# First expert layer of a mixture-of-experts block as seven half-block products instead of eight, on one core of a Trainium2

## The chip, the cores and the metric

The kernel runs as one launch on one core of a Trainium2 chip. The metric is the device time of the launch in microseconds. The run before the change took 3153.5 us in the median of three runs (3152.42 to 3153.73). The engines are named as the profile names them: PE is the matrix engine (TensorE) and PEld its weight loads, DVE the vector engine, ACT the scalar engine, POOL GpSimd, SP the engine that starts most transfers.

## The reference, cut to what matters

The program computes three phases in a row: a conditioning phase (`cond_phase`), linear attention with an adapter and a router (`attention_phase`), and a mixture of experts (`expert_phase`). Only the last is touched. It is, for each of 8 experts:

```python
xe = jnp.where(valid[..., None], xf[tok_idx], 0.0)
h = jax.nn.gelu(jnp.einsum('ech,ehf->ecf', xe, w1), approximate=True)
ye = jnp.einsum('ecf,efh->ech', h, w2)
```

`h` (the token width) is 512, `f` (the hidden width) is 2048, and an expert has 1024 token slots, in two groups of 512. The rows of `ye`, times the router's share, are added to the output at their token's row.

## The kernel before, in words

`expert_phase` makes 16 passes: 8 experts times two groups of 512 tokens. `k` is 0 for an expert's first group and 1 for its second. Pass 0 and pass 15 are written out, and a hardware loop of seven rounds runs two passes each (k=1 of one expert, then k=0 of the next).

The hidden width is cut into FC = 16 chunks of 128. For chunk `f`, `tensor_pass` (L1894) makes the first layer's product: four slices of the contraction, each in the three half-precision products of `PASSES` (high by high, high by low, low by high, which stand in for fp32), so 12 matmuls of 128x128 by 128x512 into one PSUM bank (helper `three_passes`, L86). Then `y_block` (L1884) makes the second layer for the chunk two back: 4 row blocks of tokens by 3 matmuls, again 12 of 512 columns, into four banks that gather over the whole pass. ACT applies the GELU to each chunk (L1927), DVE splits it into a high and a low half (L1952, L1954).

At chunks 8 to 11 PE also turns the next pass's gathered tokens (`x_transposes`, L1881, four 128x128 fp32 transposes per group); ACT and DVE write their halves to `xt` (L1913, L1918). The weights of the next expert come in 512 KB pieces by `load_expert` into four staging slots; ACT writes the high halves (`split_hi`, L1862 and L1863), DVE the low ones (`split_lo`, L1867 and L1869). `chunk_at` says in which chunk of which pass a piece is converted: in pass 0 beside its own products, afterwards 12 pieces from chunk 4 on in a k=1 pass and 4 in the first chunks of the k=0 pass. After a pass DVE scales the four row blocks of results with the router's share into `ys` (`y_evacuate`, L1943), and POOL adds them to the output with indirect transfers (L1991).

All order is fixed by hand: every engine walks its own list, and `wait(engine, signal, pass, n)` holds it until a semaphore has been raised n times in that pass.

Of the kernel before, what the change touches and what calls it, by code (L numbers as in the profile page):

```python
# [14 lines left out]
P = 128  # L15
# [1761 lines left out]
def expert_phase(nc, table, tokens, slots, weights, out):  # L1777
# [3 lines left out]

    EXPERTS, FC, Q = 8, 16, 4
    _, AT = constant_tables()
    PASSES_ALL = 2 * EXPERTS
    with ExitStack() as ctx, Semaphores(nc) as semaphores:
# [6 lines left out]
        bank = [ctx.enter_context(nc.psum_tensor(f"e_bank{i}", [P, 512], F32)) for i in range(8)]  # L1792
        ident = sb("ident", [P, P])
        slot_sb = sb("slot_sb", [P, Q, 2, EXPERTS, 2], I32)
        stage = sb("stage", [P, 4, 2 * E])
        w1 = sb("w1", [P, FC, CH, 2, P], F16)
        w2 = sb("w2", [P, FC, 2, E], F16)
        take = sb("take", [P, 2, Q], I32)
# [3 lines left out]
        xt = sb("xt", [P, 2, CH, 2, E], F16)  # L1802
# [7 lines left out]
        w_hi, w_lo = sem("w_hi", FC), sem("w_lo", FC)  # L1810
# [3 lines left out]
        x_tr, h_mm, y_mm = sem("x_tr", Q), sem("h_mm", FC), sem("y_mm", FC)  # L1814
        x_hi, gelu_done = sem("x_hi", Q), sem("gelu_done", FC)
        x_lo, h_hi, h_lo = sem("x_lo", Q), sem("h_hi", FC), sem("h_lo", FC)
        y_done = sem("y_done", Q)

        def back(p, f, n):

            if f >= n:
                return p, f - n
            return None if isinstance(p, int) and p == 0 else (p - 1, f - n + FC)

        def run(eng, one):


# [6 lines left out]
        def is_last(p):  # L1834
            return isinstance(p, int) and p == PASSES_ALL - 1

        def following(p, e, k):
            return (p + 1, e, 1) if k == 0 else (p + 1, e + 1, 0)


        def load_expert(sp, e):
            for c in range(FC):
                if c >= 4:
                    wait(sp, w_lo, e, c - 3)
                elif not (isinstance(e, int) and e == 0):
# [12 lines left out]
        def split_hi(act, e, c, readers):
            wait(act, stage_in[c % 4], e, c // 4 + 1)
# [13 lines left out]
        def x_transposes(pe, p, k, q):  # L1873
# [4 lines left out]
            elif not (isinstance(p, int) and p == 0):  # L1878
                wait(pe, x_lo, p - 1, Q - 1 + q)
# [238 lines left out]
```

## Time and profile before

| | |
|---|---|
| median of three runs | 3153.5 us |
| profiled execution: its own time | 3150.67 us |
| its span, first to last instruction | 3148.9 us |
| mean granted clock of PE | 0.977 |
| expert phase, first matmul of a first layer | at 1768.28 us of the span |
| last matmuls of the expert phase issued from | 3123.73 us |

The profile is one execution. Its own time is 1.8 us more than its span and 2.8 us less than the median. In listings of instructions in order of time, a row is a start, a length, an engine, a source line, the output and input tiles with their shapes, and a count when like instructions are merged. PE's matmuls overlap: the last one of a block ends about 0.16 us after the next block may start, so blocks are measured from start to start.

### The profile page before, as it was taken

Reading aid. Unit: us, or ns where it says so; the run is one execution under the profiler, and the core shown is the slowest. Engines: PE = TensorE matmul, PEld = TensorE weight load, DVE = VectorE, ACT = ScalarE, POOL = GpSimd, SP = SyncE. Lnnn points to the kernel's source line nnn. Section 1 sums busy time; section 2 is a strip of 40 time slices with the busy share of each in tenths; the row PEclk is TensorE's granted clock in tenths of the full one; section 3 lists DMA queues with packets and bytes.
Section 4 is the critical chain, followed back from the end, with each engine's and each line's share of the span. In section 5 each row is a group of like instructions: output and inputs, shape, how many; then the busy total and the mean of one; then the engine's idle time right before and its main releaser. Section 6 shows DMA issues by size and latency. Waiting matters only on the chain. (4 is left out here: it accounts for less than half of the span.)

```text
span 3148.9 us, 43842 instructions
## 1 busy us (share of the span) xinstructions
PE 2980.4 (95%) x16084; PEld 1506.7 (48%) x16084; DVE 1557.3 (49%) x3471; ACT 954.6 (30%) x1763; POOL 852.3 (27%) x1028
## 2 busy tenths in 40 slices
PE   6999999986999999999998699999999999999997
PEld 3444455433555555555555344444444444444443
DVE  6555565653556556656656344242434343343421
ACT  6344333332433333333333223131312222221310
POOL 3344444332234334324324111110111111111100
PEclk9999999997999999999999799999999999999999
DMA  4010011002323222222212323131323223232311
GB/s 162 27 41 17 38 41 41 1 27 86 122 74 108 67 83 90 78 72 90 90 61 76 125 79 117 25 112 35 107 54 88 64 62 87 54 96 47 89 14 14
DMA packets 72350, 217.28 MB, mean 69 GB/s; under 512 B 14048, under 2 KB 14896, under 8 KB 67472
## 3 DMA queue, kind: packets, MB, share of 16 engines
q1 hardware_dynamic: 36240, 124.62, 11.4%
q0 software_dynamic: 26752, 73.83, 9.7%
q10 hardware_dynamic: 9216, 16.78, 1.4%
q8 instruction: 109, 1.79, 0.2%
q14 instruction: 33, 0.27, 0.0%
HBM read 175.30 MB, written 42.34 MB: 69 GB/s over the span
## 5 line engine op out<-in xcount | busy, mean ns | idle before, releaser
L1890 PE MATMUL e_bank<-e_w,e_hh 128*128 128x512 f16 x3072 | 704.7, 379 | 5.0 <-DVE e_ys L1943 5.0
L86 PE MATMUL e_bank<-e_xt,e_w 128*128 128x512 f16 x3072 | 706.9, 380 | 2.1 <-DVE e_xt L1918 1.4
L1952 DVE CAST e_hh<-e_hf 128x512 f16<-128x512 f32 x256 | 111.0, 434 | 741.8 <-ACT e_hf L1927 741.8
L1890 PEld LDWEIGHTS e_bank<-e_w,e_hh 128*128 128x128 f16 x3072 | 299.2, 98 | 371.4 <-DVE e_ys L1943 12.3
L86 PEld LDWEIGHTS e_bank<-e_xt,e_w 128*128 128x128 f16 x3072 | 300.5, 98 | 353.9 <-issue 4.9
L1927 ACT ACTIVATE e_hf<-e_bank 128x512 f32<-128x512 f32 x256 | 152.9, 597 | 923.9 <-PE e_bank L86 923.9
L881 POOL TENSOR_TENSOR c_acc<-c_acc,c_lagged 128x448 f32<-128x448 f32 (+6 forms) x224 | 170.8, 763 | 121.2 <-DVE c_lagged L777 106.0
L86 PE MATMUL a_bank<-a_ct,a_wq 128*128 128x512 f16 x768 | 175.4, 392 | 11.4 <-DMA a_ct<-cond_t 10.8
L1954 DVE TENSOR_TENSOR e_hh<-e_hf,e_hh 128x512 f16<-128x512 f32 x256 | 177.3, 692 | 8.8
L86 PE MATMUL a_bank<-a_wk,a_ct 128*128 128x512 f16 x768 | 176.1, 379 | 0.0
L86 PE MATMUL a_bank<-a_wv,a_ct 128*128 128x512 f16 x768 | 175.9, 379 | 0.0
L1975 POOL COPY e_take<-e_slot_sb 128x4 int32 (+1 forms) x16 | 3.0, 187 | 630.9 <-PE e_bank L1881 627.2
L86 PE MATMUL a_bank<-a_wo,a_ot 128*128 128x512 f16 x768 | 171.0, 379 | 1.3 <-DVE a_ot L1628 1.3
L1723 POOL TENSOR_TENSOR a_rstd<-a_var_e,a_half_pow 128x1 f32<-128x1 f32 x32 | 27.2, 850 | 455.1 <-DVE a_var_e L1641 455.1
L1991 POOL DMA_INDIRECT out_dram<-e_ys,e_give x64 | 104.2, 1629 | 162.6 <-DVE e_ys L1943 145.7
L1967 POOL TENSOR_TENSOR e_dummy<-e_dummy 128x1 f32<-128x1 f32 x84 | 46.8, 557 | 365.2 <-DVE e_ys L1943 363.8
L86 PEld LDWEIGHTS a_bank<-a_ct,a_wq 128*128 128x128 f16 x768 | 76.5, 100 | 107.4 <-issue 22.5
L86 PEld LDWEIGHTS a_bank<-a_wo,a_ot 128*128 128x128 f16 x768 | 75.0, 98 | 91.8 <-DVE a_ot L1628 1.4
L86 PEld LDWEIGHTS a_bank<-a_wk,a_ct 128*128 128x128 f16 x768 | 75.1, 98 | 83.4
L86 PE MATMUL c_bank<-c_ct_h,c_wtemp 128*128 128x512 f16 x384 | 95.2, 414 | 18.5 <-DVE c_ct_h L799 16.3
L86 PEld LDWEIGHTS a_bank<-a_wv,a_ct 128*128 128x128 f16 x768 | 72.9, 100 | 78.1
L1619 DVE SCALAR_TENSOR_TENSOR a_phq<-a_bank,a_phq 128x512 f16<-128x512 f32 x64 | 44.3, 692 | 129.1 <-ACT a_phq L1501 129.1
(258 smaller groups left out, 4374.0 us busy)
## 6 DMA issues: line engine op xcount, KB each, us to landing
e_stage<-in_experts_dram SPq DMA_DIRECT2D x128, 512.0 KB, 3.5
c_xt_in<-in_x_t_dram SPq DMA_DIRECT2D x8, 1024.0 KB, 7.6
c_x_in<-in_x_dram SPq DMA_DIRECT2D x8, 1024.0 KB, 4.8
cond_t<-c_prod_h SPq DMA_DIRECT2D x8, 1024.0 KB, 3.8
a_ct<-cond_t SPq DMA_DIRECT2D x32, 256.0 KB, 3.5
a_xr<-in_x_dram SPq DMA_DIRECT2D x32, 256.0 KB, 3.4
out_dram<-a_xo ACTq DMA_DIRECT2D x32, 256.0 KB, 2.0
tokens<-a_y ACTq DMA_DIRECT2D x32, 256.0 KB, 2.0
```

The source lines that it names most:

```text
L86: last = pe.matmul(out, lhs(a), rhs(b), start=(i == 0), stop=(i == n - 1))
L881: pool.tensor_tensor(late, late, blocks(lagged[:, LAG_AT[j]:LAG_AT[j] + LAG_SIZE[j]], L - j), ALU.add).then_inc(sum_done.sem, 1)
L1619: dve.scalar_tensor_tensor(phq[:, i, 1, :], bank[i % 2][:], 0.0, phq[:, i, 0, :], ALU.max, ALU.subtract).then_inc(q_lo.sem, 1)
L1723: pool.tensor_tensor(rstd[:], var_e[:], half_pow[:], ALU.pow).then_inc(rstd_done.sem, 1)
L1890: last = pe.matmul(bank[4 + q][:], hh[:, f % 4, a, q * P:q * P + P], w2[:, f, w, :], start=(f == 0 and i == 0), stop=(f == FC - 1 and i == 2))
L1927: act.activation(hf[:, f % 2, :], bank[f % 2][:], ACT.Gelu_apprx_tanh, scale=1.0 / WS).then_inc(gelu_done.sem, 1)
L1952: dve.tensor_copy(hh[:, f % 4, 0, :], hf[:, f % 2, :]).then_inc(h_hi.sem, 1)
L1954: dve.tensor_tensor(hh[:, f % 4, 1, :], hf[:, f % 2, :], hh[:, f % 4, 0, :], ALU.subtract).then_inc(h_lo.sem, 1)
L1967: pool.tensor_tensor(dummy[:, n:n + 1], dummy[:, 15:16], dummy[:, 15:16], ALU.add)
L1975: pool.tensor_copy(take[:, k, :], column(e, k, 0)).then_inc(take_done.sem, 1)
L1991: pool.indirect_dma_start(out=out, out_offset=bass.IndirectOffsetOnAxis(give[:, k, q:q + 1], 0), in_=ys[:, q, :], in_offset=None, bounds_c ...
```

## The change

Two neighbouring chunks of the hidden width form a pair (`PAIRS` = 8 per pass). The first layer of a pair is a product of a 2x2 block matrix of weights (even or odd chunk, first or second half of the contraction: A11, A12, A21, A22) and a 2x2 block matrix of tokens (halves of the contraction, halves of the 512 tokens: B11, B12, B21, B22). It is now computed with seven block products in place of eight. A block product (`product`) is two contraction slices by three half-precision products: 6 matmuls of 256 columns, each with its own 128x128 weights.

The seven left operands are A11, A12, A22 and four sums S1 to S4, made in fp32 on DVE from the staged weights (`weight_sums`: S1 = A21+A22, S2 = S1-A11, S3 = A11-A21, S4 = A12-S2), then split in halves by ACT and DVE. The seven right operands are B11, B21, B22 and T1 to T4, made in the same way from the turned tokens (`x_first_sums`, `x_second_sums`). Products 1, 6, 7 and 4 gather in one bank (`chain`), 5 and 3 in another (`third`), 2 in a third (`second`); ACT copies three states of these banks to SBUF (`p1`, `p5`, `u1`) and DVE adds them to the others to give three of the four result blocks.

The order of PE in a pair is: products 1, 5, 2, 6, 3; the second layer of the previous pair's even chunk (12 matmuls of 512); product 7; half of the second layer of the odd chunk (6); product 4; the other half (6); in pairs 1 to 4 one group of transposes. `pair_at` places the weight conversions: in pass 0 in pairs 0 to 6, in later k=0 passes in pairs 0 to 4, in k=1 passes in pairs 2 to 4. A staging slot is now freed two at a time. `y_evacuate` runs in two parts, two row blocks in pair 0 of the next pass and two in pair 1. After the last pass the last two chunks are multiplied row block by row block (`last_pair`), and each row block can be scaled and added as soon as it is finished. The indirect transfers and the number of bytes loaded stay as they were.

The core of the diff, without the removed lines (they are in the functions above) and the lists of semaphores:

```diff
+    PAIRS, H = FC // 2, GT // 2
...
+    A11, A12, A22, S1, S2, S3, S4 = range(7)
+    B11, B21, B22, T1, T2, T3, T4 = range(7)
+    X_ORDER = (B11, B21, T1, T2, B22, T3, T4)
...
         slot_sb = sb("slot_sb", [P, Q, 2, EXPERTS, 2], I32)
...
         w2 = sb("w2", [P, FC, 2, E], F16)
+        w_sum = sb("w_sum", [P, 4, 2 * P])
         take = sb("take", [P, 2, Q], I32)
         give = sb("give", [P, 2, Q], I32)
         share = sb("share", [P, 2, Q], I32)
...
+        xt = sb("xt", [P, CH, E])
+        x_sum = sb("x_sum", [P, 4, 2, H])
+        xs = sb("xs", [P, 2, 7, 2, 2, H], F16)
+        p1, p5, u1 = sb("p1", [P, H]), sb("p5", [P, H]), sb("u1", [P, H])
+        pre = sb("pre", [P, 2, E])
         hf = sb("hf", [P, 2, E])
         hh = sb("hh", [P, 4, 2, E], F16)
...
+        def back(p, j):
+            if j >= 1:
+                return p, j - 1
+            return None if isinstance(p, int) and p == 0 else (p - 1, PAIRS - 1)
...
+        def pair_at(p, e, k, j):
+            if is_first(p):
+                return (e, j + 1, None) if j + 1 < PAIRS else None
+            if k == 1:
+                return (e + 1, j - 2, (p, 2 * j - 2)) if 2 <= j < 5 and not is_last(p) else None
+            return (e, j + 3, (p - 1, 2 * j + 8)) if j < 5 else None
...
+        def weight_sums(dve, e, i):
+            pair_staged(dve, e, i)
+            if i >= 1:
+                wait(dve, w_lo, e, i)
+            elif not (isinstance(e, int) and e == 0):
+                wait(dve, w_lo, e - 1, PAIRS)
+            a11, a12, a21, a22 = staged(i, 0)[:, 0:2 * P], staged(i, 0)[:, 2 * P:E], staged(i, 1)[:, 0:2 * P], staged(i, 1)[:, 2 * P:E]
+            dve.tensor_tensor(w_sum[:, 0, :], a21, a22, ALU.add).then_inc(w_sums.sem, 1)
+            dve.tensor_tensor(w_sum[:, 2, :], a11, a21, ALU.subtract).then_inc(w_sums.sem, 1)
+            wait(dve, w_sums, e, 4 * i + 1)
+            dve.tensor_tensor(w_sum[:, 1, :], w_sum[:, 0, :], a11, ALU.subtract).then_inc(w_sums.sem, 1)
+            wait(dve, w_sums, e, 4 * i + 3)
+            dve.tensor_tensor(w_sum[:, 3, :], a12, w_sum[:, 1, :], ALU.subtract).then_inc(w_sums.sem, 1)
...
+        def weight_hi_plain(act, e, i, readers):
+            pair_staged(act, e, i)
             if readers:
                 wait(act, y_mm, *readers)
...
+            act.activation(w2[:, 2 * i, 0, :], stage[:, 2 * i % 4, E:2 * E], ACT.Copy, scale=WS).then_inc(w_hi.sem, 1)
+            act.activation(w1[:, i, A11:A12 + 1, :, 0, :], staged(i, 0).rearrange("p (s c t) -> p s c t", s=2, c=2),
+                           ACT.Copy, scale=WS)
+            act.activation(w1[:, i, A22, :, 0, :], halves(staged(i, 1)[:, 2 * P:E]), ACT.Copy, scale=WS).then_inc(w_hi.sem, 1)
+        def weight_hi_sums(act, e, i):
+            wait(act, w_sums, e, 4 * i + 4)
+            act.activation(w1[:, i, S1:S4 + 1, :, 0, :], sums_of(w_sum[:]), ACT.Copy, scale=WS).then_inc(w_hi.sem, 1)
+        def weight_hi_last(act, e, i):
+            act.activation(w2[:, 2 * i + 1, 0, :], stage[:, (2 * i + 1) % 4, E:2 * E], ACT.Copy, scale=WS).then_inc(w_hi.sem, 1)
+        def low_half(dve, dst_hi, dst_lo, src):
+            return dve.scalar_tensor_tensor(dst_lo, src, WS, dst_hi, ALU.mult, ALU.subtract)
+        def weight_lo_plain(dve, e, i):
+            wait(dve, w_hi, e, 4 * i + 2)
+            low_half(dve, w1[:, i, A11:A12 + 1, :, 0, :], w1[:, i, A11:A12 + 1, :, 1, :],
+                     staged(i, 0).rearrange("p (s c t) -> p s c t", s=2, c=2))
+            low_half(dve, w1[:, i, A22, :, 0, :], w1[:, i, A22, :, 1, :], halves(staged(i, 1)[:, 2 * P:E]))
+        def weight_lo_rest(dve, e, i):
+            wait(dve, w_hi, e, 4 * i + 3)
+            low_half(dve, w1[:, i, S1:S4 + 1, :, 0, :], w1[:, i, S1:S4 + 1, :, 1, :], sums_of(w_sum[:]))
+            low_half(dve, w2[:, 2 * i, 0, :], w2[:, 2 * i, 1, :], stage[:, 2 * i % 4, E:2 * E])
+            wait(dve, w_hi, e, 4 * i + 4)
+            low_half(dve, w2[:, 2 * i + 1, 0, :], w2[:, 2 * i + 1, 1, :], stage[:, (2 * i + 1) % 4, E:2 * E]).then_inc(w_lo.sem, 1)
...
+        def x_copy(act, p, q):
+            wait(act, x_tr, p, q + 1)
+            src = bank[3 + q] if is_first(p) else turned
+            act.activation(xt[:, :, q * P:q * P + P], quarters(src[:]), ACT.Copy).then_inc(x_copied.sem, 1)
+        def x_first_sums(dve, p):
+            wait(dve, x_copied, p, Q)
+            if not is_first(p):
+                wait(dve, x_lo, p - 1, 7)
+            b12 = xt[:, 0:2, H:2 * H]
+            dve.tensor_tensor(x_block(T1), b12, x_block(B11), ALU.subtract).then_inc(x_sums.sem, 1)
+            dve.tensor_tensor(x_block(T3), x_block(B22), b12, ALU.subtract).then_inc(x_sums.sem, 1)
+        def x_second_sums(dve, p):
+            wait(dve, x_sums, p, 1)
+            dve.tensor_tensor(x_block(T2), x_block(B22), x_block(T1), ALU.subtract).then_inc(x_sums.sem, 1)
+            wait(dve, x_sums, p, 3)
+            dve.tensor_tensor(x_block(T4), x_block(B21), x_block(T2), ALU.subtract).then_inc(x_sums.sem, 1)
+        def x_hi_half(act, p, k, n):
+            which = X_ORDER[n]
+            if which in (T1, T2, T3, T4):
+                wait(act, x_sums, p, {T1: 1, T3: 2, T2: 3, T4: 4}[which])
+            else:
+                wait(act, x_copied, p, {B11: 2, B21: 2, B22: Q}[which])
+            act.activation(xs[:, k, which, :, 0, :], x_block(which), ACT.Copy).then_inc(x_hi.sem, 1)
...
+        def product(pe, out, k, j, a, b, start):
+            n = 0
+            for c in range(2):
+                for w, x in PASSES:
+                    last = pe.matmul(out, w1[:, j, a, c, w, :], xs[:, k, b, c, x, :],
+                                     start=(start and n == 0), stop=(n == 5), skip_group_check=not start)
+                    n += 1
+            return last
+        def five_products(pe, p, e, k, j):
+            before = back(p, j)
+            if j == 0:
+                wait(pe, x_lo, p, 1)
+            if k == 0:
+                wait(pe, w_lo, e, j + 1)
+            if before:
+                wait(pe, gelu_21, before[0], before[1] + 1)
+            product(pe, chain, k, j, A11, B11, True).then_inc(m1.sem, 1)
+            if j == 0:
+                wait(pe, x_lo, p, 3)
+            if before:
+                wait(pe, c12_done, before[0], before[1] + 1)
+            product(pe, third, k, j, S1, T1, True).then_inc(m5.sem, 1)
+            product(pe, second, k, j, A12, B21, True).then_inc(m2.sem, 1)
+            if j == 0:
+                wait(pe, x_lo, p, 4)
+            wait(pe, p1_copied, p, j + 1)
+            product(pe, chain, k, j, S2, T2, False).then_inc(m6.sem, 1)
+            if j == 0:
+                wait(pe, x_lo, p, 5)
+            wait(pe, p5_copied, p, j + 1)
+            product(pe, third, k, j, S4, B22, False).then_inc(m3.sem, 1)
+        def seventh_product(pe, p, k, j):
+            if j == 0:
+                wait(pe, x_lo, p, 6)
+            wait(pe, u1_copied, p, j + 1)
+            product(pe, chain, k, j, S3, T3, False).then_inc(m7.sem, 1)
+        def fourth_product(pe, p, k, j):
+            if j == 0:
+                wait(pe, x_lo, p, 7)
+            wait(pe, c22_done, p, j + 1)
+            product(pe, chain, k, j, A22, T4, False).then_inc(m4.sem, 1)
+        def second_layer(pe, f, qs):
+            for q in qs:
                 for i, (a, w) in enumerate(PASSES):
                     last = pe.matmul(bank[4 + q][:], hh[:, f % 4, a, q * P:q * P + P], w2[:, f, w, :],
                                      start=(f == 0 and i == 0), stop=(f == FC - 1 and i == 2))
...
+            return last
+        def even_chunk(pe, p, j):
+            if j == 0 and not is_first(p):
+                wait(pe, y_done, p - 1, Q)
+            wait(pe, h_lo, p, 2 * j + 1)
+            second_layer(pe, 2 * j, range(Q)).then_inc(y_mm.sem, 1)
+        def odd_chunk_start(pe, p, j):
+            wait(pe, h_lo, p, 2 * j + 2)
+            last = second_layer(pe, 2 * j + 1, range(2))
+            if j == PAIRS - 1:
+                last.then_inc(y_half.sem, 1)
+        def odd_chunk_end(pe, p, j):
+            second_layer(pe, 2 * j + 1, range(2, Q)).then_inc(y_mm.sem, 1)
+        def last_pair(pe):
+            wait(pe, h_lo, PASSES_ALL - 1, FC)
+            for q in range(Q):
+                second_layer(pe, FC - 2, (q,))
+                second_layer(pe, FC - 1, (q,)).then_inc(y_last.sem, 1)
         def tensor_pass(pe, p, e, k):
...
+            for j in range(PAIRS):
+                before = back(p, j)
+                five_products(pe, p, e, k, j)
+                if before:
+                    even_chunk(pe, *before)
+                seventh_product(pe, p, k, j)
+                if before:
+                    odd_chunk_start(pe, *before)
+                fourth_product(pe, p, k, j)
+                if before:
+                    odd_chunk_end(pe, *before)
+                if 1 <= j < 1 + Q and not is_last(p):
+                    x_transposes(pe, p + 1, j - 1)
         def scalar_pass(act, p, e, k):
...
+            for j in range(PAIRS):
+                before = back(p, j)
+                job = pair_at(p, e, k, j)
+                more = not is_last(p)
+                wait(act, m1, p, j + 1)
+                act.activation(p1[:], chain, ACT.Copy).then_inc(p1_copied.sem, 1)
+                wait(act, m5, p, j + 1)
+                act.activation(p5[:], third, ACT.Copy).then_inc(p5_copied.sem, 1)
+                wait(act, m6, p, j + 1)
+                act.activation(u1[:], chain, ACT.Copy).then_inc(u1_copied.sem, 1)
+                if more and 2 <= j < 2 + Q:
+                    x_copy(act, p + 1, j - 2)
+                wait(act, c12_done, p, j + 1)
+                if before:
+                    wait(act, h_lo, before[0], 2 * before[1] + 1)
+                act.activation(hf[:, 0, :], pre[:, 0, :], ACT.Gelu_apprx_tanh, scale=1.0 / WS).then_inc(gelu_0.sem, 1)
                 if job:
...
+                    weight_hi_plain(act, *job)
+                    weight_hi_sums(act, *job[0:2])
+                if more and j == 6:
+                    for n in (2, 3):
+                        x_hi_half(act, p + 1, 1 - k, n)
+                if more and j == 7:
+                    for n in (5, 6):
+                        x_hi_half(act, p + 1, 1 - k, n)
+                wait(act, c22_done, p, j + 1)
+                if before:
+                    wait(act, h_lo, before[0], 2 * before[1] + 2)
+                act.activation(hf[:, 1, H:E], pre[:, 1, H:E], ACT.Gelu_apprx_tanh, scale=1.0 / WS).then_inc(gelu_22.sem, 1)
+                if job:
+                    weight_hi_last(act, *job[0:2])
+                if more and j in (4, 5, 6):
+                    x_hi_half(act, p + 1, 1 - k, {4: 0, 5: 1, 6: 4}[j])
+                wait(act, m4, p, j + 1)
+                act.activation(hf[:, 1, 0:H], chain, ACT.Gelu_apprx_tanh, scale=1.0 / WS).then_inc(gelu_21.sem, 1)
+        def h_halves(dve, p, j, odd):
+            f = 2 * j + odd
+            wait(dve, (gelu_21 if odd else gelu_0), p, j + 1)
+            if f >= 4:
+                wait(dve, y_mm, p, f - 3)
+            elif not is_first(p):
+                wait(dve, y_mm, p - 1, FC + f - 3)
+            dve.tensor_copy(hh[:, f % 4, 0, :], hf[:, odd, :]).then_inc(h_hi.sem, 1)
+            wait(dve, h_hi, p, f + 1)
+            dve.tensor_tensor(hh[:, f % 4, 1, :], hf[:, odd, :], hh[:, f % 4, 0, :], ALU.subtract).then_inc(h_lo.sem, 1)
+        def y_evacuate(dve, p, k, qs):
+            if 0 in qs:
+                wait(dve, give_done, p, 1)
+                if not is_first(p):
+                    wait(dve, y_out, p - 1, Q)
+            for q in qs:
+                if is_last(p):
+                    dve.wait_ge(y_last.sem, q + 1)
                 dve.tensor_scalar(ys[:, q, :], bank[4 + q][:], share[:, k, q:q + 1].bitcast(F32), None,
                                   ALU.mult).then_inc(y_done.sem, 1)
         def vector_pass(dve, p, e, k):
...
+            for j in range(PAIRS):
+                job = pair_at(p, e, k, j)
+                more = not is_last(p)
+                if j == 1 and not is_first(p):
+                    wait(dve, y_mm, p - 1, FC)
+                    y_evacuate(dve, p - 1, 1 - k, range(2, Q))
                 if job:
...
+                    weight_sums(dve, *job[0:2])
+                if more and j == 6:
+                    x_second_sums(dve, p + 1)
+                if more and j == 7:
+                    x_lo_half(dve, p + 1, 1 - k, 4)
+                wait(dve, m2, p, j + 1)
+                wait(dve, p1_copied, p, j + 1)
+                dve.tensor_tensor(pre[:, 0, 0:H], second, p1[:], ALU.add).then_inc(c11_done.sem, 1)
+                wait(dve, m3, p, j + 1)
+                wait(dve, u1_copied, p, j + 1)
+                dve.tensor_tensor(pre[:, 0, H:E], third, u1[:], ALU.add).then_inc(c12_done.sem, 1)
+                h_halves(dve, p, j, 0)
+                if job:
+                    weight_lo_plain(dve, *job[0:2])
+                if more and j == 5:
+                    x_first_sums(dve, p + 1)
+                wait(dve, m7, p, j + 1)
+                wait(dve, p5_copied, p, j + 1)
+                dve.tensor_tensor(pre[:, 1, H:E], chain, p5[:], ALU.add).then_inc(c22_done.sem, 1)
+                if job:
+                    weight_lo_rest(dve, *job[0:2])
+                if j == 0 and not is_first(p):
+                    wait(dve, y_half, p - 1, 1)
+                    y_evacuate(dve, p - 1, 1 - k, range(2))
+                if more and j >= 5:
+                    for n in {5: (0, 1), 6: (2, 3), 7: (5, 6)}[j]:
+                        x_lo_half(dve, p + 1, 1 - k, n)
+                h_halves(dve, p, j, 1)
...
```

## Rows read from the trace of the kernel before

**Rows 1.** The page: engines' busy time with share, and the ending chain by engine.
```profile
PE 2980.4 (95%) x16084; PEld 1506.7 (48%) x16084; DVE 1557.3 (49%) x3471; ACT 954.6 (30%) x1763; POOL 852.3 (27%) x1028
...
PE 42%; DVE 1%; issue 0%; DMA 0%; POOL 0%; DVEq 0%; ACT 0%; POOLq 0%
```

**Rows 2.** Groups by line and shape, PE, the expert phase: busy us, mean ns | idle.
```profile
L86 PE MATMUL e_bank<-e_xt,e_w 128*128 128x512 f16 x3072 | 706.9, 380 | 2.1 <-DVE e_xt L1918 1.4 <-DVE e_w L1869 0.5 <-issue 0.2
L1890 PE MATMUL e_bank<-e_w,e_hh 128*128 128x512 f16 x3072 | 704.7, 379 | 5.0 <-DVE e_ys L1943 5.0
L1881 PE MATMUL e_bank<-e_ident,e_xg 128*128 128x128 f32 x256 | 40.3, 283 | 23.4 <-DMA e_xg<-tokens,e_take 23.4
```

**Rows 3.** Stretch of one pass: PE, PEld, DVE, ACT, POOL busy; clock, DMA, GB/s.
```profile
2199.27:2284.41 85.14, 84.80 (x401) 39.37 (x400) 39.28 (x66) 25.41 (x46) 12.92 (x17) 1.00 0.38 101
```

**Rows 4.** Instructions in order of time, one steady chunk with a weight conversion.
```profile
2212.57 2.75 PE L86 MATMUL e_bank<-e_xt,e_w 128*128 128x512 f16 x12
...
2215.16 2.75 PE L1890 MATMUL e_bank<-e_w,e_hh 128*128 128x512 f16 x12
2215.36 0.60 ACT L1927 ACTIVATE e_hf<-e_bank 128x512 f32<-128x512 f32 x1 [4.58 <-PE e_bank L86]
2215.85 0.62 ACT L1862 ACTIVATE e_w<-e_stage 128x512 f16<-128x512 f32 x1
2215.99 0.43 DVE L1952 CAST e_hh<-e_hf 128x512 f16<-128x512 f32 x1 [3.80 <-ACT e_hf L1927]
...
2216.45 0.69 DVE L1954 TENSOR_TENSOR e_hh<-e_hf,e_hh 128x512 f16<-128x512 f32 x1
2217.06 0.68 DVE L1867 SCALAR_TENSOR_TENSOR e_w<-e_stage,e_w 128x512 f16<-128x512 f32 x1
```

**Rows 5.** Waits of PE, 1860 to 3100 us: total us, times, longest.
```profile
PE e_bank L1890 <- DVE e_ys L1943: 5.0, 15, 0.3
```

**Rows 6.** PE in order of time, narrow matmuls of the attention phase.
```profile
1518.62 1.53 PE L1330 MATMUL a_bank<-a_v_h,a_phk 128*128 128x130 f16 x24
1519.99 0.60 PE L1368 MATMUL a_bank<-a_cst,a_xr 128*128 128x128 f32 x4
...
1524.10 1.56 PE L1341 MATMUL a_bank<-a_kv,a_phq 128*128 128x132 f16 x24 [0.48 <-DVE a_kv L1557]
```

**Rows 7.** DVE groups by shape, 1650 us to the end: busy, mean ns.
```profile
L1943 DVE TENSOR_SCALAR e_ys<-e_bank,e_share 128x512 f32<-128x512 f32 x64 | 43.6, 745 | 17.3 <-PE e_bank L1890 17.3
...
L1575 DVE TENSOR_TENSOR a_o<-a_bank,a_nrm 128x256 f32<-128x256 f32 x3 | 1.2, 414 | 0.0
```

**Rows 8.** ACT groups by shape, same stretch: busy, mean ns.
```profile
L1484 ACT ACTIVATE a_kv<-a_bank 64x195 f16<-64x195 f32 x12 | 4.0, 330 | 0.2
...
L1484 ACT ACTIVATE a_kv<-a_bank 64x130 f16<-64x130 f32 x6 | 1.7, 278 | 0.1
```

**Rows 9.** The opening of the expert phase, in order of time.
```profile
1766.90 0.60 ACT L1913 ACTIVATE e_xt<-e_bank 128x512 f16<-128x512 f32 x1 [0.36 <-PE e_bank L1881]
...
1768.28 7.41 PE L86 MATMUL e_bank<-e_xt,e_w 128*128 128x512 f16 x24 [1.41 <-DVE e_xt L1918]
...
1769.11 0.15 PEld L86 LDWEIGHTS e_bank<-e_xt,e_w 128*128 128x128 f16 x1 [0.28 <-issue]
1769.53 0.15 PEld L86 LDWEIGHTS e_bank<-e_xt,e_w 128*128 128x128 f16 x1 [0.28 <-issue]
...
1776.17 2.76 PE L86 MATMUL e_bank<-e_xt,e_w 128*128 128x512 f16 x12 [0.49 <-DVE e_w L1869]
```

**Rows 10.** The end of the kernel, in order of time.
```profile
3123.73 7.93 PE L1890 MATMUL e_bank<-e_w,e_hh 128*128 128x512 f16 x36
...
3131.70 2.73 DVE L1943 TENSOR_SCALAR e_ys<-e_bank,e_share 128x512 f32<-128x512 f32 x4 [5.99 <-PE e_bank L1890]
3133.31 1.57 POOL L1991 DMA_INDIRECT out_dram<-e_ys,e_give  x1 [70.32 <-DVE e_ys L1943]
...
3138.90 1.56 POOL L1991 DMA_INDIRECT out_dram<-e_ys,e_give  x1 [0.30 <-issue]
```

More of the change, by code:

```diff
@@ L1880, in x_transposes @@
             for c in range(CH):
-                last = pe.transpose(bank[2 + q % 2][:, c * P:c * P + P], xg[:, q, c * P:c * P + P], ident[:])
+                last = pe.transpose(to[:, c * P:c * P + P], xg[:, q, c * P:c * P + P], ident[:])
             last.then_inc(x_tr.sem, 1)
-        def y_block(pe, p, f):
-            if f == 0 and not (isinstance(p, int) and p == 0):
-                wait(pe, y_done, p - 1, Q)
-            wait(pe, h_lo, p, f + 1)
-            for q in range(Q):
+        def product(pe, out, k, j, a, b, start):
[6 more added lines that the diff above has]
+            return last
@@ L1921, in scalar_pass @@
-        def scalar_pass(act, p, e, k):
-            for f in range(FC):
-                wait(act, h_mm, p, f + 1)
-                two = back(p, f, 2)
-                if two:
-                    wait(act, h_lo, two[0], two[1] + 1)
-                act.activation(hf[:, f % 2, :], bank[f % 2][:], ACT.Gelu_apprx_tanh, scale=1.0 / WS).then_inc(gelu_done.sem, 1)
-                job = chunk_at(p, e, k, f)
-                if job:
-                    c = job[1]
-                    split_hi(act, *job, None if isinstance(p, int) and p == 0 else
-                             ((p, c + 1) if k == 1 else (p - 1, c + 1)))
-                if 8 <= f < 8 + Q and not is_last(p):
-                    x_hi_half(act, p + 1, 1 - k, f - 8)
@@ L1937, in y_evacuate @@
-        def y_evacuate(dve, p, k):
-            wait(dve, y_mm, p, FC)
-            wait(dve, give_done, p, 1)
-            if not (isinstance(p, int) and p == 0):
-                wait(dve, y_out, p - 1, Q)
-            for q in range(Q):
+            return last
[4 more added lines that the diff above has]
+            second_layer(pe, 2 * j, range(Q)).then_inc(y_mm.sem, 1)
@@ L1972, in gathers @@
         def gathers(pool, p, e, k):
-            if not (isinstance(p, int) and p == 0):
+            if not is_first(p):
                 wait(pool, x_tr, p - 1, Q)
@@ L1982, in additions @@
         def additions(pool, p, e, k):
-            if not (isinstance(p, int) and p == 0):
+            if not is_first(p):
                 wait(pool, y_out, p - 1, Q)
```

147 lines of the change are left out of this document (62 added, 85 removed).

## The prediction, as it was written before the change was run

> **What bounds the kernel now.** I read the page first. PE is busy for 95% of the span and no other engine is above half [rows 1]; the ending chain of the expert phase runs on PE almost alone (the chain covers only this phase, so its 42% is the phase). Next the groups of PE by line: the first layer (L86) and the second (L1890) have 3072 matmuls each and take 705 to 707 us each, with 2 and 5 us idle before them [rows 2]. Then the listing in time, for the true rate: a block of 12 starts at 2212.57 and the next at 2215.16 [rows 4], so 12 matmuls of 512 columns take 2.59 us, 215.9 ns each. At 2.4 GHz 512 columns are 213.3 ns: PE streams at its full granted clock (1.00 [rows 3]) and only 2.6 ns per matmul are not columns. A pass is 85.14 us [rows 3]: 32 blocks are 82.9, and the other 2.2 us are four groups of transposes and one wait of 0.33 us for DVE's scaling of the results (5.0 us in 15 passes [rows 5]). Only columns can be saved here. DVE has 39.3 busy us of 85.1 in a pass full of weight conversions, ACT 25.4 [rows 3]: there is room, but not for any order of work.
>
> **Part 1, the columns.** A pair's first layer had 24 matmuls of 512 columns (5.18 us) and gets 42 of 256. What does one of 256 take? The trace has 24 of 130 columns, each with its own 128x128 half-precision weights, from 1518.62 to 1519.99: 57.1 ns each, against 54.2 ns of columns [rows 6]. So a new set of weights every 57 ns hides completely; at 256 columns there is twice the time for it. 256/2.4 is 106.7, plus 2.5: 109.2 ns, 4.59 us per pair, 0.595 less than before. The weights that have to be loaded rise from 24 to 42 sets per pair for this layer; the bound from above is 118 ns, 9 ns more, which is the excess of the 132-column group when its 1.56 us are shared out over 24 with the pipeline's end left in. That end is paid once per block, so I stay with 109.2.
>
> The Trainium skill (TensorE: Matmul & The Clock Gate, Part 3, What overlaps and what doesn't) says that a weight load overlaps running matmuls only where the row groups differ; all loads here use the full array. The 57 ns of rows 6 speak against it, as do blocks with no gap for 12 loads of 98 ns.
>
> Taken from the second pair of pass 0 on, 127 pairs by 0.595 are **-75.6 us**. The second layer keeps its 3072 matmuls.
>
> **Part 2, does the other work fit into a pair of 9.77 us (4.59 + 5.18)?** I lay out one pair, T = 0 at its first product, product = 0.655 us. Lags from rows 4: last matmul of a block to ACT 0.20 us (2215.16 to 2215.36), ACT to DVE 0.03, DVE to DVE 0.03. Durations on DVE: cast 0.43, 512 wide 0.69, next start 0.61 after the last [rows 4]; 256 wide 0.41 [rows 7]; so 1024 wide 1.2. On ACT: 0.60 and 0.62 at 512, the next start 0.49 later [rows 4]; 0.33 at 195 and 0.28 at 130 columns [rows 8], so 0.38 at 256 and about 1.0 at 1024.
> - Copies: product 1 ends 0.66, `p1` is ready at 1.24; product 6 needs it at 1.97. `p5` is ready by 1.9 (needed 2.62), `u1` by 3.2 (needed 5.87). All hidden, 0.7 us the least.
> - Product 3 ends 3.28; DVE's second sum 3.48 to 3.89; GELU to 4.52; DVE splits to 5.70. ACT converts the plain weights 4.4 to 5.8, DVE their low halves 5.85 to 6.9.
> - Product 7 ends 6.53, DVE's c22 sum could start 6.73, starts 6.9, is done 7.31. Product 4 wants it at 7.82: 0.5 us to spare. Then low halves of the sums and of both second-layer pieces to 9.75.
> - Product 4 ends 8.48, the last GELU 9.06, the next pair's product 1 wants it at 9.77. DVE splits the odd chunk to about 10.8, then the four weight sums (1.6 us) to 12.4, the first sum to 12.8, and has to be at the second sum at 9.77 + 3.48 = 13.25.
>
> So a steady pair with a weight conversion costs PE nothing, with 0.5 us to spare in two places, and pairs without one have much more. The same holds for tokens in pairs 5 to 7 (the two sums of pair 5 take 1.3 us in place of 1.05). The extra ACT work of a pair (1.0 us of copies, up to 1.0 for the sums) lies in its idle time. The cover is PE's second layer: without it each of these lags would be bare.
>
> **Part 3, where it does not fit.**
> - Pairs 0 and 1 of a k=0 pass have conversions and DVE's four scalings as well (0.745 each [rows 7], 0.66 start to start). After pair 0 DVE is at T' + 2.5 rather than T' + 1.0; two scalings to 3.85 hold the even chunk (wanted 3.28) for 0.6; sums and splits then bring c22 to 9.5, against 8.5 in the shifted pair. Together 1.7 us, seven passes: +11.9. The old wait goes (15 times 0.33, -5.0). In k=1 passes no conversion lies in pairs 0 and 1 and the scalings fit. Net **+7.0**. Ends: 0 (order of DVE kinder than drawn) to 3.5 us per pass.
> - Pass 0 converts one pair ahead: low halves are done at 9.75, the next pair wants them at 9.77; about 0.1 us in each of four pairs. In its pairs 5 and 6 token sums and splits come on top: c22 0.9 us late and the weights behind it, 1.4 and 1.9 us. **+3.8**, ends 1 and 8.
> - The opening. The old chunk 2 starts at 1776.17 [rows 9], after two chunks. In the new one ACT's last token copy ends at about 1767.5 as in rows 9, two DVE sums, then two more (2.7 us), only then the low halves: product 1 near 1771. PE runs at half clock at first, as before (weight loads 0.42 us apart at 1769.11 and 1769.53 for 512 columns [rows 9]), 1.3 us per product, so product 3 ends near 1776.5. Then the serial chain of pair 0 with nothing to hide it (sum, GELU, splits, conversions of pair 1, 6.4 us) lets pair 1 start near 1783, and PE, mostly idle there, may be at 1.2 GHz for some 4 us: 1785 in effect. **+8.8**, ends 5 and 14.
> - The end. After product 4 of the last pair the last splits need 1.8 us, 1.3 of which the odd chunk covers: +0.5. Then row block by row block: before, scaling starts at 3131.70 after all matmuls and POOL's four transfers at 3133.31 to 3138.90, 1.86 apart [rows 10]. Now the first row block is done 3 by 1.295 = 3.9 us ahead of the last, POOL starts 3.9 us sooner, and its 1.86 us pace, slower than PE's 1.30, sets the end: -3.9. Net **-3.4**, ends -4.5 and 0.
>
> **Sum.** -75.6 + 7.0 + 3.8 + 8.8 - 3.4 = -59.4. The profiled execution's 3150.67 (span 3148.9 plus 1.8 around it) becomes 3091.3; it lies 2.8 us below the median shown, so **3094 us** for the median.
>
> **Rivals.**
> 1. My sum, PE-bound with DVE stalls at pass changes: 0.62, own range 3086 to 3104.
> 2. Stalls mostly absent (passes take 80.3 us flat, opening +5): 3082. For it: half of my stall terms are margins of tenths of a microsecond. 0.12.
> 3. DVE is slower in company than alone: a conversion pair is 0.5 us over its slack. 56 pairs of passes 1 to 14 by 0.5: +28, 3122. For it: two slacks of just 0.5 us, some twenty DVE instructions with waits per pair; against: in rows 4 waits cost 0.03. 0.15.
> 4. 256-column matmuls take 118 ns: 5376 by 9 ns, +48, 3142. Against it rows 6. 0.03.
> 5. Slower than before: DVE's round in a conversion pair, which I draw as 9.1 to 9.2 us of 9.77, is really above 10.8, so each of the 56 pairs pays over 1.06 us; from there on the gain of 59 is gone. At 11.1 us a pair (+75) it is 3169. It would take DVE operations 20% longer than their rows. 0.07.
> 6. Weights not hidden behind matmuls: 98 ns more on each of 5376, +527 us, near 3620. Blocks of 57 ns per matmul exclude it in this very engine [rows 6]. 0.01. It is the skill's rule on row groups, in this kernel.
> That fewer products would not be issued is not possible: the counts stand in the code.
>
> **Numbers.** Differences of 0.2% (6 us) are about what this kernel's measurement tells from none. Faster: 1 to 3 and most of 4, 0.91; within 0.2%: 0.01; slower: 0.08. The range runs from rival 2, 3082, to just past rival 3, 3123, and leaves out 4 to 6 and the tails of 2 and 3.
>
> **What would show it.** Blocks of six 256-column matmuls start 0.655 us apart (step 1); a pass without conversions in pairs 0 and 1 takes 80 us and a k=0 pass 81 to 82; PE's waits name DVE's c22 sum and `e_ys` in seven passes each, not in every pair (steps 2, 3); pair 1 starts near 1783; POOL's first output transfer starts before the last matmul (the end). If PE waits for DVE in every pair with a conversion, rival 3 or 5 is right; if blocks of six are 0.7 us apart, rival 4. I'm wrong most easily in the slack of 0.5 us before product 4.

## The result, and the profile after

The changed kernel takes 3094.55 us (median of four runs, 3094.28 to 3095.27) against 3152.96 us for the kernel before (four runs): ratio 0.9817, 95% interval 0.98 to 0.9834. The forecast was 3094. The profiled span went from 3148.9 to 3092.5 us, 56.4 less, where the sum had said 59.4. The agreement of the totals is partly luck: it hides one cost of about 9 us that the prediction did not know, as shown below.

The page of the changed kernel, the lines that answer to [rows 1] and [rows 2] (engines' busy time; the two costliest groups):

```profile
PE 2907.5 (94%) x18388; PEld 1729.8 (56%) x18388; DVE 1917.0 (62%) x4287; ACT 1228.2 (40%) x2451; POOL 854.8 (28%) x1028
...
L2041 PE MATMUL e_bank<-e_w,e_hh 128*128 128x512 f16 x3072 | 725.7, 379 | 2.8 <-DVE e_ys L2141 2.4
L1997 PE MATMUL e_bank<-e_xs,e_w 128*128 128x256 f16 x5376 | 655.1, 274 | 25.6 <-DVE e_pre L2170 11.6
```

PE stays the bound, but its idle time in the first layer rose from 2.1 to 25.6 us, and DVE went from 49% to 62% busy. What PE waited for in the expert phase (total, times, longest):

```profile
PE e_bank L1997 <- DVE e_pre L2170: 11.6, 10, 3.9
PE e_bank L1997 <- issue: 8.2, 6, 1.5
PE e_bank L1997 <- DVE e_xs L1975: 3.9, 1, 3.9
PE e_bank L2041 <- DVE e_ys L2141: 2.4, 7, 0.3
PE e_bank L1997 <- DVE e_w L1921: 1.9, 3, 1.4
```

Two lines are as forecast: `e_ys` in seven passes, the c22 sum (the last of DVE's three sums in a pair, L2170, which product 4 needs) in seven and three times in pass 0, not in every pair. The line "issue" was not forecast: PE waits for nothing that the profile names, six times.

A steady pair with a conversion, and behind it the change to pair 1 of a k=0 pass (instructions in order of time, the answer to [rows 4]):

```profile
2262.11 3.44 PE L1997 MATMUL e_bank<-e_xs,e_w 128*128 128x256 f16 x30
2265.38 2.75 PE L2041 MATMUL e_bank<-e_w,e_hh 128*128 128x512 f16 x12
2267.97 0.82 PE L1997 MATMUL e_bank<-e_xs,e_w 128*128 128x256 f16 x6
2268.63 1.46 PE L2041 MATMUL e_bank<-e_w,e_hh 128*128 128x512 f16 x6
2269.07 0.42 DVE L2170 TENSOR_TENSOR e_pre<-e_bank,e_p 128x256 f32<-128x256 f32 x1
2269.92 0.82 PE L1997 MATMUL e_bank<-e_xs,e_w 128*128 128x256 f16 x6
2270.57 1.46 PE L2041 MATMUL e_bank<-e_w,e_hh 128*128 128x512 f16 x6
...
2271.87 3.44 PE L1997 MATMUL e_bank<-e_xs,e_w 128*128 128x256 f16 x30
...
2275.66 2.76 PE L2041 MATMUL e_bank<-e_w,e_hh 128*128 128x512 f16 x12 [0.35 <-DVE e_ys L2141]
2278.25 0.82 PE L1997 MATMUL e_bank<-e_xs,e_w 128*128 128x256 f16 x6
2278.91 1.46 PE L2041 MATMUL e_bank<-e_w,e_hh 128*128 128x512 f16 x6
...
2280.77 0.41 DVE L2170 TENSOR_TENSOR e_pre<-e_bank,e_p 128x256 f32<-128x256 f32 x1
...
2281.24 0.83 PE L1997 MATMUL e_bank<-e_xs,e_w 128*128 128x256 f16 x6 [0.87 <-DVE e_pre L2170]
```

Thirty narrow matmuls take 3.27 us (2262.11 to 2265.38), 109 ns each, six take 0.66, and the pair 9.76 (to 2271.87): the drawing of 0.655 and 9.77 holds. The c22 sum ends at 2269.49, 0.43 us before product 4 starts (0.5 forecast); of this 0.06 is the lag from DVE to PE, so 0.37 us is to spare. In the next pair the even chunk starts at 2275.66 rather than 2271.87 + 3.27 = 2275.14, and product 4 at 2281.24 rather than 1.29 us behind 2278.91, at 2280.20: 0.52 + 1.04 = 1.56 us lost. The other signs came too: the k=1 pass from 2182.23 takes 79.9 us (80 forecast), the k=0 pass behind it 81.4 without the back edge (81 to 82), and POOL's first output transfer starts at 3076.71, 2 us before the last matmul has been issued.

The hardware loop's back edge (the jump from the end of a round to its start), then the opening with PE's last block (in order of time):

```profile
2342.24 1.46 PE L2041 MATMUL e_bank<-e_w,e_hh 128*128 128x512 f16 x6
2342.44 0.38 ACT L2118 ACTIVATE e_hf<-e_bank 128x256 f32<-128x256 f32 x1 [1.00 <-PE e_bank L1997]
...
2344.77 3.45 PE L1997 MATMUL e_bank<-e_xs,e_w 128*128 128x256 f16 x30 [1.07 <-issue]
```

```profile
1768.12 6.56 PE L1997 MATMUL e_bank<-e_xs,e_w 128*128 128x256 f16 x36 [3.95 <-DVE e_xs L1975]
...
1778.54 0.81 PE L1997 MATMUL e_bank<-e_xs,e_w 128*128 128x256 f16 x6 [3.87 <-DVE e_pre L2170]
...
1780.79 6.31 PE L1997 MATMUL e_bank<-e_xs,e_w 128*128 128x256 f16 x30 [1.43 <-DVE e_w L1921]
...
3073.50 5.35 PE L2041 MATMUL e_bank<-e_w,e_hh 128*128 128x512 f16 x24 [0.37 <-DVE e_hh L2131]
```

At the back edge the last six matmuls have been issued by 2342.24 + 1.29 = 2343.53; the GELU that the next product needs is ready at 2342.82; the product starts at 2344.77, 1.24 us late. (The row's idle time, 1.07, is less, because the pipeline end of the last matmul, about 0.16 us, counts as busy. Over the six edges the idle time is 1.07 to 1.55 us and the time lost 1.2 to 1.7.) In the opening, pair 1's thirty matmuls take 6.1 us where 3.27 is normal.

The kernel before already stood at its back edge, by a little. Its first one:

```profile
2018.14 2.75 PE L1890 MATMUL e_bank<-e_w,e_hh 128*128 128x512 f16 x12
...
2021.05 2.76 PE L86 MATMUL e_bank<-e_xt,e_w 128*128 128x512 f16 x12 [0.16 <-issue]
```

That is 0.32 us beyond the 2.59 of the block; the third and the sixth edge lost 0.19 and 0.13 us, the other three nothing.

### The profile page after: what moved, and what is told of

Same layout as the page of the kernel before. It is cut to its first block and busy times, and to the rows that moved or that the text cites. A ratio compares the mean times of both kernels' runs of the same rounds, so it can differ in the third digit from the quotient of the medians.

```text
span 3092.5 us, 50880 instructions
## 1 busy us (share of the span) xinstructions
PE 2907.5 (94%) x18388; PEld 1729.8 (56%) x18388; DVE 1917.0 (62%) x4287; ACT 1228.2 (40%) x2451; POOL 854.8 (28%) x1028
## 5 line engine op out<-in xcount | busy, mean ns | idle before, releaser
L2041 PE MATMUL e_bank<-e_w,e_hh 128*128 128x512 f16 x3072 | 725.7, 379 | 2.8 <-DVE e_ys L2141 2.4
L1997 PE MATMUL e_bank<-e_xs,e_w 128*128 128x256 f16 x5376 | 655.1, 274 | 25.6 <-DVE e_pre L2170 11.6
L1997 PEld LDWEIGHTS e_bank<-e_xs,e_w 128*128 128x128 f16 x5376 | 526.1, 98 | 162.9 <-issue 15.4
L1921 DVE SCALAR_TENSOR_TENSOR e_w<-e_stage,e_w 128x512 f16<-128x512 f32 (+1 forms) x256 | 148.2, 620 | 11.9 <-ACT e_w L1911 11.9
L2089 ACT ACTIVATE e_p<-e_bank 128x256 f32<-128x256 f32 x128 | 49.0, 383 | 233.0 <-PE e_bank L1997 233.0
L2112 ACT ACTIVATE e_hf<-e_pre 128x256 f32<-128x256 f32 x128 | 53.4, 417 | 178.4 <-DVE e_pre L2170 178.4
```

What stands on the lines that cost most here:

```text
L1921: return dve.scalar_tensor_tensor(dst_lo, src, WS, dst_hi, ALU.mult, ALU.subtract)
L1997: last = pe.matmul(out, w1[:, j, a, c, w, :], xs[:, k, b, c, x, :], start=(start and n == 0), stop=(n == 5), skip_group_check=not start)
L2041: last = pe.matmul(bank[4 + q][:], hh[:, f % 4, a, q * P:q * P + P], w2[:, f, w, :], start=(f == 0 and i == 0), stop=(f == FC - 1 and i == 2))
L2089: act.activation(p1[:], chain, ACT.Copy).then_inc(p1_copied.sem, 1)
L2112: act.activation(hf[:, 1, H:E], pre[:, 1, H:E], ACT.Gelu_apprx_tanh, scale=1.0 / WS).then_inc(gelu_22.sem, 1)
```

## The experiments

The phases ahead of the experts vary by some microseconds from execution to execution (the first product starts between 1763.5 and 1772.3 us), so beside the ratios I compare "the stretch", the time from the first product to the start of PE's last block (24 matmuls): 1305.4 us in the trace after (3073.50 - 1768.12), 1303.7 and 1304.5 in two more runs of the changed kernel.

**The yardstick.** The changed kernel, unaltered.

> The changed kernel itself, as the yardstick for the runs beside it on this chip. Expected: 58 us below the kernel before, span near 3092.5 us, and again six gaps of PE at the back edge of the expert loop, 1.24 to 1.7 us each from the last block's issue to the next.

Measured: 3092.86 us, ratio 0.9822 (0.9804 to 0.9839), span 3089.3, again six waits on "issue", 7.9 us in all. That is 56.4 us below the kernel before on the same chip (58 expected), and the gaps are there again.

**1. PE's loop written out.**

```diff
-                run(pe, tensor_pass)
+                tensor_pass(pe, 0, 0, 0)
+                for t in range(1, EXPERTS):
+                    tensor_pass(pe, 2 * t - 1, t - 1, 1)
+                    tensor_pass(pe, 2 * t, t, 0)
+                tensor_pass(pe, PASSES_ALL - 1, EXPERTS - 1, 1)
```

> Only PE's hardware loop of seven rounds is written out; all other engines keep theirs. Theory A (back edge: PE's instruction stream is late after the jump, because only 12 matmuls, 1.95 us, stand behind the last wait that blocks): the six gaps of 1.2 to 1.7 us go, 9 us less than the changed kernel, near 3085. Rival B (the gap belongs to the start of a k=1 pass, to a wait on the last GELU or the token halves that the profile does not name): the gaps stay, no difference. Rival C: a longer program must be fetched all the time and PE gets small gaps elsewhere, slower than the changed kernel.

Measured: 3086.62 us, ratio 0.9803 (0.9788 to 0.9817), 6.2 us below the yardstick's median. The intervals of the two ratios overlap, the traces do not leave it open: no wait on "issue" is left, and the stretch is 1295.55 us, 8.1 and 9.8 less than in the yardstick and the trace after.

```profile
1769.04 6.11 PE L1997 MATMUL e_bank<-e_xs,e_w 128*128 128x256 f16 x36 [3.94 <-DVE e_xs L1975]
...
3064.59 5.35 PE L2041 MATMUL e_bank<-e_w,e_hh 128*128 128x512 f16 x24 [0.37 <-DVE e_hh L2131]
```

The gaps go with the jump: B and C fall. Theory A's reason, too little work behind the last wait, is not tested by this run; experiments 4 and 6 bear on it.

**2. Half of the scalings on ACT.** ACT scales row block 2 ahead of the copy `p1` and row block 3 behind it; they have a semaphore of their own.

```diff
-                if j == 1 and not is_first(p):
-                    wait(dve, y_mm, p - 1, FC)
-                    y_evacuate(dve, p - 1, 1 - k, range(2, Q))
...
+            act.activation(ys[:, q, :], bank[4 + q][:], ACT.Copy,
+                           scale=share[:, k, q:q + 1].bitcast(F32)).then_inc(y_done_b.sem, 1)
```

> Row blocks 2 and 3 of each pass are scaled on ACT (one ahead of the copy p1, one behind it) instead of on DVE in pair 1. Theory A (DVE's list in pairs 0 and 1 of a k=0 pass is what holds PE, 1.55 us in each of seven passes): the wait before product 4 goes nearly and the wait of the even chunk too, 8 to 11 us less than the changed kernel. Rival B (the stall is made in pair 0, where two scalings stay on DVE): half of it stays, 4 us less. Rival C (ACT's copies come late and product 6 waits in all 15 passes, 0.3 us each): 5 us less or nothing gained.

Measured: 3083.54 us, ratio 0.9794 (0.9777 to 0.9811), 9.3 us below the yardstick's median; stretch 1294.8 us, 8.9 to 10.6 less. Among PE's waits (its two largest but the first transfer follow) `e_ys` is gone and the c22 sum has only pass 0 left:

```profile
PE e_bank L1997 <- issue: 7.4, 6, 1.5
PE e_bank L1997 <- DVE e_pre L2185: 5.6, 3, 3.9
```

Theory A. ACT's late copies cost nothing that the trace shows.

**3. Matmuls without use in the idle first pair.** Their results are not used.

```diff
+                else:
+                    idle_work(pe, 30)
                 fourth_product(pe, p, k, j)
+                if not before:
+                    idle_work(pe, 12)
```

> In the first pair of pass 0 PE runs 30 matmuls of 256 columns into an unused bank while it waits for product 4's operand, and 12 more while it waits for the next weights; their results are not used. Theory A (the five products of the second pair run at 1.2 GHz, 6.04 us instead of 3.27, because PE had idled before them): they run at 2.4 GHz, 2.8 us less than the changed kernel. Rival B: the clock is not tied to that idle time and stays at half in the second pair, no difference. Rival C: 42 matmuls take longer than the waits that they fill and the second pair starts later, up to 2 us slower.

Measured, busy time and granted clock of pair 1's five products (the column behind POOL is the clock), first the yardstick, then this kernel:

```profile
1778.54:1784.20 5.66, 5.66 (x30) 4.15 (x31) 2.82 (x7) 1.15 (x3) 0.00 (x0) 0.57 0.59 188
```

```profile
1784.41:1787.68 3.27, 3.27 (x30) 2.94 (x31) 2.74 (x7) 1.15 (x3) 0.00 (x0) 1.00 0.64 204
```

The products run at 2.4 GHz instead of mostly 1.2: theory A for the cause, 2.4 us in place. The stretch is 1302.3 us, 1.3 to 3.0 less; the launch, 3094.17 us, ratio 0.9819 (0.9804 to 0.9834), can't tell so little.

**4. Narrow matmuls alone, in the kernel before.**

```diff
-                three_passes(pe, bank[f % 2][:], [(lambda h, c=c: w1[:, f, c, h, :], lambda h, c=c: xt[:, k, c, h, :])
-                                                  for c in range(CH)]).then_inc(h_mm.sem, 1)
+                for s in (slice(0, E // 2), slice(E // 2, E)):
+                    last = three_passes(pe, bank[f % 2][:, s], [(lambda h, c=c: w1[:, f, c, h, :],
+                                                                 lambda h, c=c: xt[:, k, c, h, s]) for c in range(CH)])
+                last.then_inc(h_mm.sem, 1)
```

> The kernel before, with each 512-column matmul of the first layer issued as two of 256 columns, each with its own weight load: 6144 narrow ones for 3072 wide ones, same columns. Theory A (a 256-column matmul costs 109.2 ns, columns plus 2.5 ns): 3072 times 2.5 ns, +8 us against the kernel before. Rival B (118 ns, weight loads partly bare): 3072 times 20 ns, +62 us. Rival C (weight loads not hidden): +300 us and more.

Measured: 3160.22 us, ratio 1.0032 (1.0021 to 1.0044), +10 us. The price of 24 narrow matmuls, start to start (PE in order of time), and the one new line among PE's waits:

```profile
1780.59 2.78 PE L86 MATMUL e_bank<-e_xt,e_w 128*128 128x256 f16 x24
1783.21 2.75 PE L1890 MATMUL e_bank<-e_w,e_hh 128*128 128x512 f16 x12
```

```profile
PE e_bank L86 <- issue: 2.5, 6, 0.7
```

2.62 us, 109.2 ns each: so twice the matmuls cost 0.03 us more per block, 7.7 us in 256 blocks. Theory A holds; B and C fall. The rest is again the back edge: its six gaps now lose 0.5 to 0.9 us each, 3.5 in all, where the kernel before lost 0.6 in all. Here no wait near the edge blocks. The first block of a round writes the bank that the GELU of chunk 14 frees; at the third edge that GELU ended at 2357.99, the last twelve matmuls (from 2362.40) had been issued by 2364.99, and the block started at 2365.55. So too little work behind a blocking wait is not the whole account. PE's stream may run ahead of PE by a limited number of matmuls, which narrow ones use up sooner; or the length of a round counts (matmuls and weight loads of PE in one: 1600 before, 2368 here, 2176 in the changed kernel). No run separates the two.

**5. The new tail alone, in the kernel before.** The `last_pair` order and a wait per row block, nothing else.

> The kernel before, with only its end changed: the last two chunks of the second layer row block by row block, each row block scaled as soon as it is done. Prediction: POOL's first output transfer starts 3.8 us earlier against the last matmul, 3.9 us less in all (no wait for the last splits here). Rival: the last transfer's landing, not its start, sets the end, and the gain is under 1 us.

Measured: 3147.16 us, ratio 0.9993 (0.9984 to 1.0002), which by itself leaves it open. The trace (answer to [rows 10]):

```profile
3127.64 5.34 PE L2024 MATMUL e_bank<-e_w,e_hh 128*128 128x512 f16 x24
...
3130.84 1.57 POOL L1994 DMA_INDIRECT out_dram<-e_ys,e_give  x1 [66.54 <-DVE e_ys L1946]
```

The first transfer starts 1.98 us before the last matmul has been issued (3127.64 + 5.18), where it started 1.81 behind it: 3.8 earlier, as forecast. From the third chunk's first matmul to the end of the span it is 1369.1 us against 1372.7: 3.6 less. The rival falls.

**6. The cover taken away.** Product 4 directly behind product 7.

```diff
-                if before:
-                    odd_chunk_start(pe, *before)
                 fourth_product(pe, p, k, j)
                 if before:
+                    odd_chunk_start(pe, *before)
                     odd_chunk_end(pe, *before)
```

> In the changed kernel product 4 is issued ahead of both halves of the previous pair's odd chunk, so nothing lies between product 7 and it. Theory A (half of the odd chunk covers DVE's c22 sum): PE waits in every pair, 0.65 us (0.20 to DVE, 0.42 the sum, 0.03) in pairs without conversions and about 0.9 with, 127 pairs: +90 us against the changed kernel. At the loop's back edge 2.6 us of matmuls now stand behind the last blocking wait instead of 1.3, so that gap should shrink by 1.3 us. Rival B (a kernel bound by columns hides it elsewhere): no difference.

Measured: 3193.7 us, ratio 1.0141 (1.0123 to 1.0158), slower than the kernel before; its span is 100 us longer than the yardstick's from the first product on.

```profile
PE e_bank L1997 <- DVE e_pre L2169: 98.2, 128, 3.9
...
PE e_bank L1997 <- issue: 5.3, 6, 1.1
```

PE waits in all 128 pairs: theory A, with 100 us for the 90 forecast (in the pass from 2389.21 on, a steady pair loses about 0.68 us without a conversion and 0.92 with one, the hidden pipeline end included). The gap at the back edge shrank by 0.5 us each, not by 1.3. Counting from the release of the wait for c22 explains most of it: in the trace after the release is at about 2340.97 and the last matmul issued at 2343.53, 2.6 us; here product 4 and 12 wide matmuls follow, 3.25 us, only 0.7 more.

**7. Two more DVE operations per conversion.** Their results are not used.

```diff
+            for n in range(2):
+                dve.tensor_tensor(unused[:, n, :], staged(i, n)[:, 0:2 * P], staged(i, n)[:, 2 * P:E], ALU.add)
```

> In the changed kernel each weight conversion gets two more 256-wide fp32 sums on DVE, written to a tile that nobody reads, ahead of the c22 sum: 0.34 us each, 0.68 us. In the trace c22 has 0.37 us to spare in a steady pair with a conversion. Theory A (just that slack, and DVE's round has room for the rest): 0.31 us in each of 56 pairs of the later passes, 17 us, and about 0.7 in the seven of pass 0, 5 us: +22 us against the changed kernel. Rival B (DVE's whole round in such a pair is already at its limit): 0.68 or more in all of 63, +43 us or more. Rival C (more room than the trace shows): under 5 us.

Measured: 3117.9 us, ratio 0.9897 (0.9881 to 0.9913); stretch 1328.2 us, 22.8 to 24.5 more. One steady pair with a conversion and a group of transposes, start to start:

```profile
2211.34 3.44 PE L2000 MATMUL e_bank<-e_xs,e_w 128*128 128x256 f16 x30
...
2221.85 3.44 PE L2000 MATMUL e_bank<-e_xs,e_w 128*128 128x256 f16 x30
```

10.51 us, where the trace after has 10.20 (2212.41 to 2222.61): 0.31 lost, the term of theory A. DVE has the slack of 0.37 us that the trace shows and no more, and its round as a whole still has room. The total agrees partly by chance. Pairs 0 and 1 of a k=0 pass, where PE waits for DVE anyway, have no slack and lose 1.33 us together (0.38 and 0.95), not 0.62, so the later passes lose 21.4 to 21.7 us (17 forecast) and pass 0 only 1.4 to 2.8 (5 forecast). So 0.68 us more of DVE per conversion costs two fifths of what the change gained.

**8. Edits 1, 2 and 3 together.**

> The changed kernel with three edits at once: PE's loop written out, row blocks 2 and 3 scaled on ACT, and matmuls without use in the idle time of the first pair of pass 0. If the three causes are separate (back edge 8 to 10 us from first product to last block, DVE's list at pass changes 9 to 11, clock 1 to 3), the stretch from the first product to PE's last block is 18 to 24 us shorter than in the changed kernel (1305.4 and 1303.7 us there), near 1283. Rival: two of them hide behind each other and it is under 15.

> The changed kernel once more, for a comparison on the chip of the combined one. Expected: first product to PE's last block 1304 to 1305 us, ratio to the kernel before 0.982.

Measured: 3077.51 us (3075.68 to 3083.16), ratio 0.9769 (0.9756 to 0.9783); the changed kernel on the same chip 3092.95 us, 0.9823 (0.981 to 0.9837). The stretch is 1283.3 us (1771.47 to 3054.80) against 1304.5: 21.2 less. The three causes are separate, and this version is faster than both kernels.

## Why the prediction was right, term by term

Between the second pair (in the kernel before the third chunk) and the last 24 matmuls the stretch fell from 1350.15 us (1776.17 to 3126.32) to 1292.71 (1780.79 to 3073.50), 57.4 less.

| term | forecast | measured, trace after |
|---|---|---|
| columns, 127 pairs | -75.6 | -75.6: 9.76 per pair; experiment 4 gives 109.2 ns alone |
| pass changes | +7.0 | 7 times 1.56, less the old waits, 7.4 in 15 passes: +3.5 |
| rest of pass 0 | +3.8 | +2.8 (0.7 and 0.4 in pair 5, 1.3 and 0.4 in pair 6) |
| opening, half clock included | +8.8 | +4.6 to pair 1's start, +2.9 for its products at half clock: +7.5 |
| the end | -3.4 | +0.5 and -3.6: -3.1 |
| back edge of the loop | not there | 8.2 us of waits, and 0.16 each that the last matmul's pipeline end hides from the idle time, 9.2; less 0.6 that the kernel before lost there: +8.6 |
| sum | -59.4 | -56.3, the spans say -56.4 |

The mechanism of the likeliest case is shown: PE bound by columns, DVE stalls at pass changes only. Experiment 2 shows the place and size of these stalls (1.7 forecast, 1.56 measured per pass), 6 and 7 show that the layout of one pair was right on both sides: remove the cover and the change is a loss, add 0.68 us to DVE and PE pays in a steady pair what exceeds the slack. Rival 3 (conversion pairs 0.5 us over) and rival 4 (118 ns) did not come (by its own working, 65.0 less 55.0 ns on top of 106.7, that bound is 117); rival 5 asked for DVE operations 20% slower, and the 256-wide sums took 0.42 us for the 0.41 of [rows 7]. Rival 6 fell with experiment 4.

The number and the mechanism came, but one step was missing: in part 2 it asked of each wait whether its data are ready, but not how long PE's instruction stream needs to get around the loop. The old term for what stood there, 0.2 us of "issue" in [rows 2], looked like nothing; it is the first back edge. Now 4.1 us pass on average (2.56 of matmuls and a gap of 1.53) between the release of the last wait that blocks (c22) and the first matmul of the next round; in experiment 6 it is 4.3. The kernel before blocked nowhere near the edge and had wide matmuls in hand. That the gap belongs to the jump is shown by experiment 1. Why it has this size is in part open: experiment 4 has gaps without a blocking wait.

The terms for the pass changes, the opening and pass 0 were each too high, by 5.8 us together, which hid most of the 8.6. In the pass changes 1.0 is the size of the stall (1.7 against 1.56), and 2.4 the old waits: the prediction took 0.33 us, the idle time in the listing, where a wait costs 0.5 from start to start (2201.70 to 2204.79, less 2.59). The opening was drawn well and came early: pair 1 starts 16.6 us after the last transposes end (1764.16), 16.1 by the forecast (1783 less 1766.86), but they end 2.7 us sooner than in the trace before. Of this 1.1 us are the phases ahead (first transposes at 1758.63 against 1759.74), which vary; the rest are shorter waits for the gathered tokens (1.1 us against 2.8), and why they are shorter is open.

The median lies where it was forecast partly because this kernel's profiled run was its usual time while that of before was a low one (2.8 us below its median).

The Trainium skill (Runtime: NRT & Kernel Launch, Instruction fetch mechanics) says that prefetch of instructions is sequential, so that a taken branch to code outside the blocks held makes the engine wait for a fetch. By that rule the edge should cost time once per round and vanish when the loop is written out, and the traces agree: six gaps that lose 1.2 to 1.7 us, none in experiment 1. The kernel before jumps too and lost nothing at three of its six edges, so what passes there can be covered. That the wait is a fetch, rather than something else in the jump, no run here shows.

## What to carry to other kernels

Where PE streams without gaps, as here, matmuls of 256 columns cost their columns plus 2.5 ns each (109.2 ns, experiment 4), so a scheme that trades columns for operations on other engines pays if every hand-over has other matmuls in front of it: list, per wait, what covers it, and the smallest slack. Such a scheme also shortens the work issued behind the last blocking wait and puts more instructions into a round. So look at the end of each round of a hardware loop for PE idle on "issue", however small it is before, or write PE's loop out. In this kernel 4.1 to 4.3 us lay between the last release and the next round; experiment 4 shows that this is no general allowance. Put once-per-pass work on the engine with room in exactly those pairs, not on the one with the best average.

## What the runs showed of the hardware that I had not expected

The back edge: at it PE lost 1.2 to 1.7 us in each of six rounds, 0.5 to 0.9 in the kernel before when its matmuls were merely narrower (experiment 4), at most 0.32 in the kernel before itself, and nothing when PE's loop was written out (experiment 1). The clock: after a pair in which PE had stood idle for 3.87 and 1.43 us (trace after) its granted clock was 0.52 over the next 6.1 us (0.57 over 5.7 in the yardstick; 1.2 GHz for most of it), and 1.00 when most of that idle time had been filled with unused matmuls (experiment 3).
